# Values of heads 11 to 15: high and low weight parts multiplied side by side instead of in three passes

### What is the reference?

```python
q2 = (q @ wiq.T + biq).reshape(N, H, D).transpose(1, 0, 2)     # N = 384, H = 16, D = 64
k2 = ...; v2 = ...                                             # likewise
scores = jnp.einsum('hnd,hmd->hnm', q2, k2) * scale + mask[None]
attn = jax.nn.softmax(scores, axis=-1)
out = jnp.einsum('hnm,hmd->hnd', attn, v2)
out = out.transpose(1, 0, 2).reshape(N, OUT_F)
return out @ wo.T + bo
```

### What was edited?

All heads use the form of heads 0 to 10. On TensorE, heads 11 to 15 go from three matmuls of 384 columns per chunk to two, and from a 64-column weight (even heads) or a mix of 128-column weights (odd heads) to one 128-column weight. On VectorE, the output's low part of these heads, one instruction from PSUM before, becomes two that follow each other: the first writes to a scratch tile, the second adds the other half of the bank.

```diff
-        SIDE_BY_SIDE = range(11)
@@ values(h), TensorE
                 for c in range(NT):
                     quarters = v2[:, c, pair, :, :].rearrange("p q d -> p (q d)")
-                    if h in SIDE_BY_SIDE:
-                        both = quarters[:, 2 * e * D:2 * (e + 1) * D]
-                        pe.matmul(bank[VALUES_BANK][:, 0:N], both, pT_hi[e][:, c, :], start=c == 0, stop=False)
-                        mm = pe.matmul(bank[VALUES_BANK][:, 0:N], both, pT_lo[e][:, c, :], start=False, stop=c == NT - 1)
-                    else:
-                        high = quarters[:, 2 * D:4 * D] if e else quarters[:, 0:D]
-                        low = quarters[:, D:(2 + e) * D]
-                        mm = three(bank[VALUES_BANK][0:D * (1 + e), 0:N], high, low, pT_hi[e][:, c, :], pT_lo[e][:, c, :],
-                                   c == 0, c == NT - 1)
+                    both = quarters[:, 2 * e * D:2 * (e + 1) * D]
+                    pe.matmul(bank[VALUES_BANK][:, 0:N], both, pT_hi[e][:, c, :], start=c == 0, stop=False)
+                    mm = pe.matmul(bank[VALUES_BANK][:, 0:N], both, pT_lo[e][:, c, :], start=False, stop=c == NT - 1)
                 mm.then_inc(values_done, 1)
@@ output_tail(h), VectorE
                 dve.wait_ge(o_hi_ready, h + 1)
-                ins = dve.scalar_tensor_tensor(out=rest if h in SIDE_BY_SIDE else o_lo[a, h // 2, :],
-                                               in0=bank[VALUES_BANK][a, 0:N], scalar=bias[a, BIAS[V2], h // 2:h // 2 + 1],
-                                               in1=f32(o_hi[a, h // 2, :]), op0=ALU.add, op1=ALU.subtract)
-                if h in SIDE_BY_SIDE:
-                    step(ins)
-                    ins = dve.tensor_tensor(o_lo[a, h // 2, :], bank[VALUES_BANK][other, 0:N], rest, ALU.add)
-                ins.then_inc(o_ready, 1)
+                step(dve.scalar_tensor_tensor(out=rest, in0=bank[VALUES_BANK][a, 0:N], scalar=bias[a, BIAS[V2], h // 2:h // 2 + 1],
+                                              in1=f32(o_hi[a, h // 2, :]), op0=ALU.add, op1=ALU.subtract))
+                dve.tensor_tensor(o_lo[a, h // 2, :], bank[VALUES_BANK][other, 0:N], rest, ALU.add).then_inc(o_ready, 1)
```

### Where does the old version spend its time?

How to read it: one execution, slowest core, us unless ns; L and a number is a source line. 1 busy time by engine, 2 the same in 40 slices (tenths; PEclk the granted TensorE clock), 3 DMA queues, 4 the chain that set the end, 5 groups by cost and what they waited for, 6 DMA issues and landing times.

```text
span 331.5 us, 5192 instructions
## 1 busy us (share of the span) xinstructions
PE 317.1 (96%) x1866; PEld 293.4 (89%) x1866; DVE 260.7 (79%) x454; ACT 172.6 (52%) x284; POOL 171.1 (52%) x177
## 2 busy tenths in 40 slices
PE   4899999999999999999999999999999999999992
PEld 3799998888999999999999999999997878888760
DVE  4999999878477777956999377989889853768686
ACT  2834553242333345554333688988999753414620
POOL 5695686767677575700088546544977450200004
PEclk9999999999999999999999999999999999999998
DMA  7879545684937658497333452233235100000005
GB/s 261 307 249 350 217 128 190 150 298 77 316 116 166 240 149 240 117 341 262 124 127 125 128 179 71 73 113 111 87 90 175 65 0 2 0 0 1 2 2 190
DMA packets 28312, 48.37 MB, mean 146 GB/s; under 512 B 13712, under 2 KB 18688, under 8 KB 28288
## 3 DMA queue, kind: packets, MB, share of 16 engines
q1 hardware_dynamic: 23984, 40.92, 38.7%
q10 hardware_dynamic: 2096, 4.72, 4.5%
q0 software_dynamic: 2208, 2.42, 2.7%
HBM read 38.58 MB, written 3.96 MB: 128 GB/s over the span
## 4 chain that ended last, share of the span: by engine, by line
PE 86%; DVE 8%; ACT 3%; issue 1%; DMA 1%; DVEq 0%; ACTq 0%
PE psum L516 23%; PE psum L517 23%; PE psum L518 23%; PE psum L646 5%; PE psum L621 2%; PE psum L620 2%; DVE pT_lo L1263 2%; PE psum L661 1%; PE psum L660 1%; PE psum L787 1%; DVE probs L1135 1%; PE psum L811 1%; ACT probs L907 1%; DVE ffn_out L1437 1%; DMA rows<-x_rows 1%
## 5 line engine op out<-in xcount | busy, mean ns | idle before, releaser
L841 ACT ACTIVATE w_hi<-raw 128x1024 fp32r<-128x1024 f32 x56 | 58.6, 1055 | 17.7 <-PE psum L518 15.8
L458 POOL DMA_INDIRECT layer<-staged x48 | 53.1, 1105 | 26.0 <-DMA layer<-staged 9.9
L422 POOL TENSOR_TENSOR w_lo<-raw,w_hi 128x1024 fp32r<-128x1024 f32 x20 | 50.4, 2528 | 29.1 <-ACT w_hi L841 27.5
L518 PE MATMUL psum<-xT_hi,w_lo 128*128 128x384 f32 x184 | 61.8, 336 | 0.0
L516 PE MATMUL psum<-xT_hi,w_hi 128*128 128x384 f32 x184 | 61.8, 336 | 0.0
L517 PE MATMUL psum<-xT_lo,w_hi 128*128 128x384 f32 x184 | 61.8, 336 | 0.0
L1041 DVE TENSOR_TENSOR w_lo<-raw,w_hi 128x1024 fp32r<-128x1024 f32 x36 | 45.9, 1278 | 7.1 <-ACT w_hi L841 6.8
L484 POOL TENSOR_SCALAR probs<-probs,row_inv 128x384 f32<-128x384 f32 x48 | 27.3, 585 | 33.4 <-DVE row_inv L1142 33.4
L894 ACT ACTIVATE yT_hi<-psum,bias 128x384 fp32r<-128x384 f32 x24 | 14.0, 581 | 57.0 <-PE psum L518 54.8
L516 PE MATMUL psum<-yT_hi,w_hi 128*128 128x384 f32 x128 | 43.1, 337 | 0.0
L518 PE MATMUL psum<-yT_hi,w_lo 128*128 128x384 f32 x128 | 43.0, 336 | 0.0
(11 more groups left out here) (186 smaller groups left out, 675.9 us busy)
## 6 DMA issues: line engine op xcount, KB each, us to landing
raw<-weights SPq DMA_DIRECT2D x56, 512.0 KB, 4.3
ffn_raw<-w_gate_up ACTq DMA_DIRECT2D x6, 512.0 KB, 4.9
layer<-picked SPq DMA_DIRECT2D x3, 576.0 KB, 8.1
rows<-x_rows SPq DMA_DIRECT2D x3, 512.0 KB, 4.0
k_hi<-k_hi SPq DMA_DIRECT2D x16, 96.0 KB, 2.2
k_lo<-k_lo SPq DMA_DIRECT2D x16, 96.0 KB, 2.1
ffn_raw<-w_down ACTq DMA_DIRECT2D x4, 352.0 KB, 6.0
out_rows<-rows SPq DMA_DIRECT2D x5, 256.0 KB, 2.0
```

The lines of the kernel that those rows point to most:

```text
L422: pool.tensor_tensor(w_lo[:, r, :], raw[r][:], w_hi[:, r, :].bitcast(F32), ALU.subtract) \
L458: pool.indirect_dma_start(layers[g], bass.IndirectOffsetOnAxis(ap=staged[b][:, 0, g:g + 1], axis=0), staged[b][:, 1, g:g + 1], None).then_ ...
L518: return pe.matmul(out_ap, a_lo, b_hi, start=False, stop=last)
L841: act.activation(w_hi[:, r, :], raw[r][:], ACT.Copy).then_inc(hi_split, 1)
```

### What were the times without the change?

| | |
|---|---|
| time, median of 3 runs | 333.24 us (333.12 to 333.67) |
| profiled execution: time | 333.24 us |
| profiled execution: span from first to last instruction | 331.5 us |
| TensorE matmul busy | 317.1 us, 96% of the span |
| VectorE busy | 260.7 us, 79% |
| ScalarE busy | 172.6 us, 52% |
| granted TensorE clock, mean | 0.997 of full speed |
| chain that ended last | TensorE 86%, VectorE 8%, ScalarE 3% |

### What was predicted before the run?

TensorE's waits for VectorE or ScalarE were to swallow the saving in slots 12 to 14; head 14's 0.28 us and head 15's 0.52 us sum to 0.8 us, 0.7 us after gaps: 332.5 us, range 332.1 to 333.1 us.

### Did it help?

Change in run time: -0.21%.

| | before | after |
|---|---|---|
| time, median of 12 runs each | 333.34 us (333.12 to 333.67) | 332.67 us (332.41 to 332.99) |
| ratio, 95% interval | | 0.9979 [0.9970, 0.9988] |
| span of the profiled execution | 331.5 us | 330.9 us |

A forecast was written before the change was run, and what follows sets the result against it.

The forecast's parts named there:

- the allowance in the forecast: A little taken off the summed gain for gaps around the fit in slot 13: from 0.8 us to 0.7 us.
- The saving of heads 11 to 13 is lost: Slots 12 to 14: matmuls finishing 0.52 us sooner only lengthen TensorE's wait for VectorE's low part of the turned probabilities.
- VectorE's additions fit: After head 11's tail VectorE idled 0.61 us for the scores; the addition of 0.56 us just fits, costing little.
- the forecast's case for a loss: Additions of heads 11 and 12 delay following turns, 1.2 us against 0.5 us gained: 333.9 us; slower by over 0.2%: 0.04.
- Head 12's addition starts head 13's values later: Slot 14: low part waits for ScalarE, so the addition only starts head 13's values later, about as much as they shorten.
- Head 14 gains 0.28 us: Its values wait for head 13's tail and addition until about 271.0; six matmuls later it is 272.05 instead of 272.33.
- Head 15 gains 0.52 us in full: Head 15's values run with TensorE back to back, so the full 0.52 us saving counts.
- The projection carries the gain to the end: The output projection behind the values keeps TensorE busy, so the summed gain of 0.8 us should reach the end.

### Why was the prediction right?

The attention runs in slots, one for each head: in each, TensorE turns one head's probabilities, multiplies the scores of the head two further on and the values of the head before. The forecast was 332.5 us, 0.7 us faster than the 333.24 us it started from; measured were 332.67 us, 0.67 us faster than 333.34 us (ratio 0.9979, 95% interval 0.9970 to 0.9988).

That the two agree so closely is in part luck, since the allowance in the forecast stood for a loss in another place, as said below.

The main cause: the fifteen matmuls taken from five heads are 2.6 us of TensorE time, but only the last two heads pass any of theirs on: head 14 passes on 0.20 us and head 15 0.52 us. With the new form in heads 14 and 15 alone the kernel was 0.81 us faster than before; with it in heads 11 to 13 alone it took 333.59 us against 333.28 us, no faster (ratio 1.0008, 0.9999 to 1.0017).

- **The saving of heads 11 to 13 is lost, since TensorE's next turn waits for VectorE.** Right. From the turn of slot 12 to the last turn, TensorE took 12.69 us before and 12.70 us after; two waits of 0.45 and 0.46 us for VectorE's low part of the turned probabilities took the matmuls' place. Shown by putting matmuls back: two more in each of heads 11 and 12 left the time at 332.65 us, and the two waits shrank to about 0.1 us.
- **VectorE's additions fit.** Right for head 11, and by a hair. Its addition of 0.55 us went into an idle time of 0.61 us; head 15's maxima began 1.60 us after the turn instead of 1.58. Nothing was left over: with that addition done three times the turn of slot 14 came 1.18 us later and the kernel took 333.78 us, 1.11 us more. So VectorE paces that slot, as the forecast's case for a loss had it, in which the additions of heads 11 and 12 delay the next turn by about 0.6 us each (333.9 us). The loss did not come, because head 11's addition was no longer than the idle time and head 12's did not delay the next turn either. The Trainium skill ("TensorE: Matmul & The Clock Gate", section "Architectural detail: the array is 16× 32×32, not 1× 128×128") says that VectorE's queue is strictly first in, first out; the trace of that run agrees, since the maxima began at 264.37 us, after the last repeat, although their first scores had ended at about 263.1 us.
- **Head 12's addition starts head 13's values later, about as much as they get shorter.** Right. From the turn of slot 14 to the projection behind those values it took 2.73 us before and 2.80 us after, and TensorE's wait ahead of the last turn shrank from 0.24 to 0.17 us. The last turn itself kept its distance of 3.82 us: the low part that it waits for was held by ScalarE's high part, for which VectorE stood idle 1.42 us before and still 0.84 us after.
- **Head 14 gains 0.28 us, since its values must wait for head 13's addition.** Right in kind, 0.08 us too large: 2.60 us from the last turn to the work behind the values became 2.40. The values started about where forecast (1.24 us after the turn, forecast about 1.27), but the first matmul stood 0.29 us ahead of the second, and the sum had put 0.174 us for each of the six, from head 15's run. The trace before already had such a first distance at this place: 0.26 us (270.69 to 270.95), and 1.64 us for head 14's nine matmuls against 1.57 us for head 15's. That the addition is what holds head 14 back is shown twice: with the new form in heads 14 and 15 alone, so without head 13's addition, head 14 gave 0.50 us; with it in heads 11 to 13 alone, head 14's nine matmuls started 0.28 us later after the turn.
- **Head 15 gains 0.52 us in full.** Right: its values took 1.57 us before and 1.05 us after. It has room for this only because head 14 gains little; where head 14 gave 0.50 us, with the new form in heads 14 and 15 alone, head 15's values came up against head 14's addition and gave 0.40.
- **The projection carries the gain to the end.** Right: 26.44 us from head 15's values to the second norm's turns before and after.

The sum of the traces is 0.20 + 0.54 - 0.01 = 0.73 us, with the 0.52 of head 15 and 0.02 of the projection blocks ahead of its values in the middle term; the forecast's sum was 0.8 us, and 0.7 after an allowance for gaps. The allowance was put down to slot 13, where nothing was lost (turns 4.44 us apart there after, 4.43 us before); it was the first distance of head 14's values that used it. One matmul of 384 columns costs 0.174 us here (1.57 us over nine), at a granted clock of 1.00, the level of 2.4 GHz. By the Trainium skill ("TensorE: Matmul & The Clock Gate", section "Back-to-back issue gap") the distance for one matmul taken by itself at that clock is N/2.4 + 2.5 ns, an estimate of 162.5 ns for 384 columns; the 174 ns of this trace, in a run with a weight load for each matmul, is longer, and the trace decides.

### What carries over to other kernels?

Before counting what a shorter stage is worth, find for each repetition what releases the step after it: here the same edit was worth nothing in three heads, behind whose values another turn waits for VectorE, and 0.20 and 0.52 us in the last two, behind whose values no turn follows. Work added on the other engine was free here as long as it fitted into the idle time ahead of that engine's next link in the chain (0.55 us into 0.61); two more additions behind it cost their full length, 1.18 us. When a change is one setting for many repetitions, apply it to some of them and look at each: the additions of heads 11 to 13 bought nothing, and head 13's alone held head 14's values back by 0.28 us.

### What did the runs show of the hardware?

The first matmul of a run of values can stand further ahead of its second than the 0.174 us that the others take. Behind a wait on VectorE it was 0.29 us for head 14's values (271.14 to 271.43), and 0.28 us for head 15's with the new form in heads 14 and 15 alone (274.74 to 275.02). The wait is not needed for it: straight behind the turns, with no wait, head 14's first distance was 0.26 us before the change (270.69 to 270.95). Where head 15's values followed the projection without a wait it was 0.18 us before and after. What sets this first distance is not shown.
